# Bias product and near count inside attention's last unit, and router logits with the router's weights stationary

**Profiler page.** One profiled execution on the slowest core, in us unless ns is written; L12 is line 12 of the kernel. 1 busy time (PEld: TensorE's weight loads), 2 busy tenths in 40 slices (PEclk: granted clock), 3 DMA queues, 4 the chain that ended last, 5 costly groups with the idle time before them and its releaser, 6 DMA issues. The chain is left out here.

```text
span 640.3 us, 12373 instructions
## 1 busy us (share of the span) xinstructions
PE 580.2 (91%) x3649; PEld 511.9 (80%) x3650; DVE 522.8 (82%) x1488; ACT 463.6 (72%) x1182; POOL 380.2 (59%) x483
## 2 busy tenths in 40 slices
PE   2779999999999999999999998779989887899983
PEld 2668899999999999999999996667878775688863
DVE  4978998988888988888988889449888876577756
ACT  2659788888888888888888888465666765255550
POOL 5856768856668766677766657165755447044430
PEclk9898999999999999999999999889898969999997
DMA  8863676666866668666666679577658654123317
GB/s 288 230 156 88 180 175 165 148 165 168 210 159 152 164 163 207 161 160 165 165 163 160 153 169 276 165 256 251 214 154 245 88 204 152 59 84 99 98 62 253
DMA packets 59649, 108.44 MB, mean 169 GB/s; under 512 B 10025, under 2 KB 32607, under 8 KB 59327
## 3 DMA queue, kind: packets, MB, share of 16 engines
q1 hardware_dynamic: 57711, 102.53, 59.8%
q0 software_dynamic: 1872, 5.12, 2.3%
HBM read 38.63 MB, written 18.66 MB: 89 GB/s over the span
## 5 line engine op out<-in xcount | busy, mean ns | idle before, releaser
L406 POOL TENSOR_TENSOR sc<-sc,rc 128x128 f32<-128x128 f32 (+3 forms) x256 | 176.3, 720 | 112.6 <-DVE rc L805 112.6
L644 ACT ACTIVATE sc<-sc,nm 128x128 f32<-128x128 f32 (+3 forms) x256 | 140.5, 552 | 0.0
L785 DVE CUSTOM_DVE_ANT_0 sc<-sps,madd 128x512 f32<-128x512 f32 (+3 forms) x256 | 119.5, 486 | 23.4 <-PE sps L522 21.5
L811 DVE TENSOR_TENSOR pl<-tps,ph 128x512 fp32r<-128x512 f32 (+1 forms) x192 | 111.3, 593 | 14.0 <-ACT ph L655 13.7
L522 PE MATMUL sps<-kk,qq 128*128 128x128 f32 (+3 forms) x512 | 106.4, 331 | 2.2 <-DVE mx L785 2.2
L655 ACT ACTIVATE ph<-tps 128x512 fp32r<-128x512 f32 (+1 forms) x192 | 96.4, 520 | 16.1 <-PE tps L537 15.3
L537 PE MATMUL tps<-ident,sc 128*128 128x128 f32 x640 | 94.4, 277 | 7.6 <-DVE pl L811 5.0
L522 PEld LDWEIGHTS sps<-kk,qq 128*128 128x128 f32 x512 | 81.8, 193 | 10.8 <-DVE mx L785 2.8
L537 PEld LDWEIGHTS tps<-ident,sc 128*128 128x128 f32 x640 | 74.4, 142 | 16.1 <-DVE pl L811 6.9
L550 PE MATMUL zps<-ph,vv 128*128 128x512 f32 (+3 forms) x256 | 79.6, 322 | 1.3 <-DVE pl L811 1.3
L550 PE MATMUL zps<-pl,vv 128*128 128x512 f32 (+3 forms) x256 | 73.8, 325 | 0.0
(11 more groups left out here) (194 smaller groups left out, 1388.4 us busy)
## 6 DMA issues: line engine op xcount, KB each, us to landing
kk<-kqt SPq DMA_DIRECT2D x128, 256.0 KB, 4.4
qq<-kqt SPq DMA_DIRECT2D x128, 128.0 KB, 2.4
ww<-in_w SPq DMA_DIRECT2D x18, 512.0 KB, 4.3
zt<-zz SPq DMA_DIRECT2D x32, 256.0 KB, 2.9
zs<-zt SPq DMA_DIRECT2D x8, 1024.0 KB, 6.3
s<-scales SPq DMA_DIRECT2D x1, 3456.0 KB
hb<-rows_in SPq DMA_DIRECT2D x23, 128.5 KB
rows_in<-zero SPq DMA_DIRECT2D x1, 2944.0 KB, 17.0
```

The source lines that it names most:

```text
L406: pool.tensor_tensor(e, e, rc[:, n % NSB, i:i + 1].to_broadcast([P, S_W[i]]), ALU.mult).then_inc(s_nrm, 1)
L644: last = act.activation(e, e, ACT.Exp, bias=nm[:, n % NSB, i:i + 1], scale=SCALE, accum_out=rs[:, n % NSB, i:i + 1])
L785: last = dve.tensor_tensor_reduce(out=sc[:, n % NSB, S_OFF[i]:S_OFF[i] + S_W[i]], in0=sps[:, where, col:col + S_W[i]], in1=madd[:, b, S_OF ...
L811: dve.tensor_tensor(pl[:, n % 2, o:o + w], tps[:, (n + m) % 2, 0:w], ph[:, n % 2, o:o + w].bitcast(F32), ALU.subtract).then_inc(s_pl[m], 1)
```

**Starting point.**

| what | value |
|---|---|
| time, median of 3 | 641.45 us |
| the profiled execution | 642.01 us, span 640.3 us |
| busy: PE, DVE, ACT, POOL | 580.2, 522.8, 463.6, 380.2 us |
| last unit of attention, PE idle ahead of the odd head's first transposes (405.57) | 1.40 us, for POOL's `sc` |
| ahead of the odd head's last transposes (408.88) | 0.85 us, for DVE's `pl` |
| granted clock, 412 to 427 us | 0.82 |
| granted clock, 505 to 530 us | 0.73 |
| chain that ended last, at 420.26 us | DMA wr<-in_wr 6.34 us, then POOL wrl, then POOL below L1330 and DVE tern L1717 in turns |
| chain that ended last, at 514.00 us | PE dps L1402 x12 (logits of the last two tiles) 2.55 us, then the shared expert on PE, ACT and DVE to 550 us |
| DVE waits for the last logits (516.57) | 1.77 us |
| POOL waits for DVE's slots, to 522.84 us | 8.19 us |
| first loads of the scattered rows have landed | 547.75 and 548.26 us; PE takes them at 551.09 us |

**Reference program.**

```python
out = jnp.einsum('bqhd,hdm->bqm', z, W_O) + b_O      # z holds v = ctx @ W_V + b_V
...
mu = jnp.mean(x, axis=-1, keepdims=True)
var = jnp.mean(jnp.square(x - mu), axis=-1, keepdims=True)
h = (x - mu) / jnp.sqrt(var + LN_EPS) * ln_gamma + ln_beta
...
probs = jax.nn.softmax(h @ router_w.T, axis=-1)       # h: 2048 x 256, router_w: 8 x 256
top_prob = jnp.max(probs, axis=-1)
top_idx = jnp.argmax(probs, axis=-1)
```

**Patch.** In attention's last unit PE does the eight bias matmuls in three portions (4, 2, 2) between its other steps, and the count's matmul ahead of the second portion. DVE makes the count early in that unit (`count_near`), and stores it and adds the bias row ahead of its last `z_add`. In the router the weights (8 columns) are stationary and 256 tokens stream, so that a pair of tiles takes 6 matmuls where it took 12; the logits then lie on 8 partitions, and for each batch ACT copies them to SBUF (`logits_out`) and PE transposes them back in four pieces (`logit_columns`). For the last batch a `shared_in` now stands ahead of `counted(3)`.

```diff
             def step(turn, p, last):
                 go = pair(turn, p, last)
+                ending = last and p == NU - 1
...
                 go(scores, 1, ODD, 3)
+                if ending:
+                    pe.wait_ge(early.r_in, 48)
+                    pe.wait_ge(s_lo[V_], at(turn, s_lo[V_], NU))
+                    bias_product(0, 4)
                 go(transposes, 0, ODD, 0)
                 go(transposes, 0, ODD, 1)
                 go(weighted, 0, EVEN)
+                if ending:
+                    pe.wait_ge(s_near, 3)
+                    pe.matmul(sps[:, 0, 0:1], ones[:], nears[:], start=True, stop=True).then_inc(s_count, 1)
+                    bias_product(4, 6)
                 go(queries, 3)
                 go(scores, 2, EVEN, 0)
                 go(transposes, 0, ODD, 2)
+                if ending:
+                    bias_product(6, HP)
...
-            pe.wait_ge(early.r_in, 48)
-            pe.wait_ge(s_lo[V_], at(HQ - 1, s_lo[V_], NU))
-            for g in range(HP):
-                last = pe.matmul(pps[:, 0, 0:D], early.bv[:, g:g + 1].to_broadcast([P, P]), early.wo[:, g, :], start=(g == 0), stop=(g == HP - 1))
-            last.then_inc(early.r_bo, 1)
-            pe.wait_ge(s_near, 3)
-            pe.matmul(sps[:, 0, 0:1], ones[:], nears[:], start=True, stop=True).then_inc(s_count, 1)
...
                 go(probs_low, 0, EVEN, 2)
+                if last and p == NU - 1:
+                    count_near(turn)
...
                 go(probs_low, 1, EVEN, 1)
+                if last and p == NU - 1:
+                    any_near()
+                    bias_row()
                 go(z_add, 0, ODD)
```

`bias_product`, `count_near`, `any_near` and `bias_row` hold the instructions that stood behind the pipeline. The router:

```diff
-                for t in range(2):
-                    cols = slice((2 * q + t) * P, (2 * q + t + 1) * P)
-                    terms = [(hsh, wrh), (hsh, wrl), (hsl, wrh)]
-                    for g, (kt, (v, w)) in enumerate((kt, vw) for kt in range(KT) for vw in terms):
-                        last = pe.matmul(rps[:, q, t, :], v[:, b, kt, cols], w[:, kt, :], start=(g == 0), stop=(g == 2 * len(terms) - 1))
+                cols = slice(q * 2 * P, (q + 1) * 2 * P)
+                terms = [(wrh, hsh), (wrl, hsh), (wrh, hsl)]
+                for g, (kt, (w, v)) in enumerate((kt, wv) for kt in range(KT) for wv in terms):
+                    last = pe.matmul(dps[0:NE, 0, cols], w[:, kt, :], v[:, b, kt, cols], start=(g == 0), stop=(g == 2 * len(terms) - 1))
+                last.then_inc(r_log, 1)
+
+            def logit_columns(b):
+
+                pe.wait_ge(r_ez, ROWS_OUT[b])
+                for t in range(QT):
+                    last = pe.transpose(dps[:, 0, t * NE:(t + 1) * NE], logit_rows[:, t * P:(t + 1) * P], ident[0:NE, 0:NE])
                 last.then_inc(r_log, 1)
...
                 project(t)
+                if t in (8, 12):
+                    logit_columns(t // 4 - 2)
...
+            logit_columns(2)
             shared_in(0, 0)
...
             logits(7)
             weights(16)
+            logit_columns(3)
+            shared_in(0, 2)
             counted(3)
-            shared_in(0, 2)
             weights(17)
...
+            def logits_out(b):
+                act.wait_ge(r_log, 3 * b + 2)
+                act.activation(logit_rows, dps[0:NE, 0, :], ACT.Copy).then_inc(r_ez, 1)
...
                     h_high((t - 3) // 2)
+                if t % 4 == 3 and t >= 7:
+                    logits_out(t // 4 - 1)
...
             size_columns()
+            logits_out(3)
             turned(16)
```

More of the change, by code:

```diff
@@ L573, in first_steps, with bias_product @@
                 go(transposes, 1, EVEN, 1)
+            def bias_product(first, end):
+                for g in range(first, end):
+                    n = pe.matmul(pps[:, 0, 0:D], early.bv[:, g:g + 1].to_broadcast([P, P]), early.wo[:, g, :], start=(g == 0), stop=(g == HP - 1))
+                if end == HP:
+                    n.then_inc(early.r_bo, 1)
             def step(turn, p, last):
                 go = pair(turn, p, last)
+                ending = last and p == NU - 1
                 if turn == 0 and p < 0:
@@ L861, in first_steps, with count_near, any_near, bias_row @@
                     go(probs_low, 1, EVEN, 1)
+            def count_near(turn):
+                dve.wait_ge(s_low, at(turn, s_low, NH - 1))
+                dve.scalar_tensor_tensor(out=near[:], in0=lowest[:], scalar=-W8 * FAR_BELOW, in1=future[:],
+                                         op0=ALU.add, op1=ALU.is_lt).then_inc(s_near, 1)
+                dve.wait_ge(s_near, 2)
+                dve.tensor_reduce(nears[:], near[:].rearrange("p b i -> p (b i)"), AX.X, ALU.add).then_inc(s_near, 1)
+            def any_near():
+                dve.wait_ge(s_count, 1)
+                dve.tensor_scalar(nears[:], sps[:, 0, 0:1], 1.0, None, ALU.min).then_inc(s_near, 1)
+                dve.wait_ge(s_near, 4)
+                dve.tensor_copy(again[:], nears[:])
+            def bias_row():
+                dve.wait_ge(early.r_bo, 1)
+                dve.tensor_tensor(early.rows[:, 0, :], early.rows[:, 0, :], pps[:, 0, 0:D], ALU.add).then_inc(early.r_bv, 1)
             def step(turn, p, last):
@@ L1163, in feed_forward @@
         aps, bps, cps, dps = ps("aps"), ps("bps"), ps("cps"), ps("dps")
+        ROWS_OUT, EXPS_OUT = (1, 3, 5, 6), (2, 4, 7, 8)
+        logit_rows = ysb[0:NE].rearrange("p a d -> p (a d)")
         rps = dps[:, 0, 0:QT * NE].rearrange("p (a t e) -> p a t e", a=2, e=NE)
@@ L1730, in choice @@
                 mxw = mx.rearrange("p (a t o) -> p a t o", a=2, o=1).to_broadcast([P, 2, 2, NE])
-                dve.wait_ge(r_log, 2 * b + 2)
+                dve.wait_ge(r_log, 3 * b + 3)
                 link(dve.tensor_reduce(mx.rearrange("p (a t) -> p a t", a=2), rps, AX.X, ALU.max))
@@ L1742, in chance @@
                 es, em, pr = (tiny[:, b % 2, n] for n in (1, 3, 4))
-                dve.wait_ge(r_ez, b + 1)
+                dve.wait_ge(r_ez, EXPS_OUT[b])
                 dve.tensor_reduce(em, e, AX.X, ALU.max).then_inc(r_link, 1)
```

**After the run.** New time over old: 0.9958, so close to no change.

The kernel with the change took 639.42 us (median of 22 runs, 636.75 to 644.31); the kernel before took 641.67 us beside it (22 runs, 638.76 to 646.3). The ratio is 0.9958, with a 95% interval of 0.9939 to 0.9977: 1.5 to 3.9 us faster. The profiled execution took 638.91 us, with a span of 636.8 us, 3.5 us less than the span before.

A forecast was written before the change was run, and what follows sets the result against it. Bounds: attention's end with its barrier, a ring of POOL's compare and DVE's ternary work, and PE's queue among the last tiles. Attention 0, tile loop nothing, last tiles 0.8: 641.45 - 0.8 = 640.6 us, 8 in 10 between 638.6 and 642.4.

The forecast's parts named there:

- the end of attention is held by the last store, not by the bias product's tail: End of attention: SyncE's queue holds the block to about 417.5 us, so some 0.1 us is freed, not 3.7.
- the router's weights wait behind weight loads whose start doesn't move: After attention: the router's weights, a 6.3 us load POOL waits for, lie behind weight loads whose start stays put.
- four bias matmuls hold the last unit up by some 0.5 us: Attention's last unit: four bias matmuls, against 1.40 us of PE idle, may delay the odd head's transposes some 0.5 us.
- nothing for this half: End of attention: moving the bias product and count into the last unit counted as 0 us.
- the tile loop gains nothing: Tile loop: PE saves perhaps half of its logits, but DVE waits for POOL only, so nothing ends sooner.
- the last logits take 1.3 us for 2.7, and the shared expert's product comes 0.8 us earlier: Last tiles: six matmuls take 1.3 us for 2.7, transposes add 0.5; weights(17) can start about 0.8 us earlier.
- The way to the other side: Last unit held up 0.5 us, four choices delayed about 0.5 us each, PE's clock low longer: 643.5 us; slower 0.17.
- the scattered rows: Behind the last tiles: the scattered rows were said to have 2 to 3 us of slack.

**Why the prediction was right in its direction, and where it missed.**

The forecast was 640.6 us, 0.8 us under the kernel before, with a range of 638.6 to 642.4 us; measured were 639.42 us, inside the range, and a ratio of 0.9958 (0.9939 to 0.9977), so 2.3 us by the medians of runs taken beside each other, and at least 1.5 by the interval. The direction and the half that carries the gain were right, the size was too small by more than half. The sum took PE's clock as given, and PE's clock rose with the change.

**The main cause.** The gain is the router half's: alone it ran at 0.9951 (0.9918 to 0.9983) of the time before, some 3.1 us less, and the attention half alone at 1.0001 (0.9961 to 1.0041). With the router half PE's clock is higher. The median granted clock of whole executions was 0.9625 and 0.964 for the kernel before (32 and 21 runs), 0.9565 for the attention half, 0.956 for it without the bias product, 0.9675 for the whole change, 0.972 for the router half with either order of the last count, 0.967 with only the last batch in the new form, and 0.976 with every logits product done twice (10 to 22 runs each). Among the 32 executions of the kernel before, a straight line through time and clock gives some 3.8 us for each 0.01 of the clock. By it the 0.0095 that the router half has more would be 3.6 us; that is an estimate, and the 3.1 us measured are near it.

Where it shows is behind the tile loop. In the three traces with tokens stationary and 8 streamed columns the granted clock was 0.67 between the last residual sum and the first output product, with 14 us at the low level. In the kernel after it was 0.91 and with the router half alone 0.92 (3.5 us low), with the old order of the last count 0.76 and with only the last batch in the new form 0.77 (10 us low in both), and with the products doubled 1.00. How the form of the logits brings this about isn't shown. In the kernel after and with the router half alone the clock fell about where it fell before, shortly behind six logits matmuls of the new form, and was back before the last six began; and with the same program of PE up to the last logits it fell 5 us after the last residual sum in one execution and 9.6 us after it in another.

How much of the gain is the clock and how much the six matmuls that PE has to do for a pair of tiles where it had twelve, is shown in part. With every logits product done twice, twelve matmuls again, the ratio was 0.9972 (0.9939 to 1.0005): by that number 1.8 of 3.1 us are left, but the interval reaches from no gain to all of it. By the line above its clock alone would have given some 4.5 us (an estimate), so the added matmuls seem to have a price too. The Trainium skill, page "TensorE: Matmul & The Clock Gate", section "What's actually happening", says that PE's default state is throttled and that activity releases the throttle. By that rule work added to PE need not cost its full time, and the traces agree: the doubled products come with a granted clock of 1.00 in that stretch.

**Step: the end of attention is held by the last store, not by the bias product's tail.** Right. The block starts 6.28 to 6.74 us after the last store was issued in five traces with the bias product behind the pipeline, and 6.37 and 6.49 us after it in two that have it inside the last unit. Taking 4.53 us of PE out of the tail shortened nothing by itself. In one execution without any bias product it was 11.71 us, for a reason that isn't known.

**Step: the router's weights wait behind weight loads whose start doesn't move.** Wrong, though it was of little account. These loads are issued behind the last store, and the store moved: with the whole change all of it came 0.9 us earlier.

**Step: four bias matmuls hold the last unit up by some 0.5 us.** Wrong in sign. The transposes started where they did, and PE's clock, which had fallen early in the last weighted product before (2.25 us from its first start to its last end, 1.47 us after), stayed high. From the last store but one to the last store it took 7.6 us in two traces with the filling and 7.8 to 8.6 us in six without it, also when the bias matmuls were left out altogether (8.48 us).

**Step: nothing for this half.** Right in the time, but for a reason that wasn't given. With the attention half alone PE stood idle for 7.91 us between the blocks, where the bias product had kept it busy to within 3.26 us of its first projection; it began that at the low clock, DVE waited 1.32 us for the first tile, and POOL's first compare came 0.15 us later than before although the router's weights had landed 0.92 us earlier. In the trace of the whole change PE was idle as long (7.79 us), but its clock fell to the low level later; DVE waited 0.32 us, and 0.78 us of the lead stayed. In these traces the half is a gain of 0.7 us in the last unit set against a colder start, and the timed runs don't resolve which is larger. That the half makes the start colder isn't shown: with attention as before, and PE idle for only 4.25 us, one trace of the router half has DVE waiting 1.41 us for the first tile as well.

**Step: the tile loop gains nothing.** Right: from POOL's first compare to the last residual sum 76.76 us before and 76.83 us after, 76.5 to 77.0 us in all eight traces, whatever form the logits had. PE was busy for 4.0 us less in it (80.50 and 76.54 us), while DVE and POOL took turns as before.

**Step: the last logits take 1.3 us for 2.7, and the shared expert's product comes 0.8 us earlier.** The mechanism holds, the sizes were too small. 1.3 us supposed the low clock; at the high one the last logits took 0.85 us. The transposes took 0.35 us on the chain, for 0.5 in the sum. DVE's choice started 0.7 us earlier relative to the last residual sum, not where it did, and the last ternary tile behind it came 0.7 us earlier too. PE's transposes of that tile, `weights(17)`, which now wait for nothing else, started 1.5 us earlier relative to that sum, where the forecast had 0.8. Of this only 0.85 us were left at the shared expert's first output product. So that this number is near the 0.8 of the forecast is in part luck. What the sum left out is the clock. Behind the first output product the traces differ too: from the first output product to the routed blocks 26.11 us before, 27.73 us with the attention half alone (a low stretch of some 7 us in it) and 27.57 without the bias product, against 25.4 to 26.2 us in the five traces with the new form. The kernel before lies within the range of the new form there, so two of three traces make this difference.

**The way to the other side** was a clock that stays low longer and hops that delay each choice. The hops from PE to ACT to PE cost nothing in the loop (76.76 and 76.83 us), and the clock went the other way.

**What stays open.** From the first routed block to the end the kernel took 89.21 us before and 87.86 us after. No instruction of that stretch is changed, and yet the three traces with the old form of the logits have 88.7 to 89.8 us there, the five with the new one 86.7 to 89.0 us; the averages lie 1.8 us apart, more than the traces gained between the last residual sum and the first output product. None to three waits for loaded rows stand on their chains: three before, 8.7 us in all, and one after, 3.4 us. Whether the change has a hand in that isn't shown, and it is 1.35 of the 3.5 us by which the two spans differ. The forecast gave the scattered rows 2 to 3 us of slack and counted on nothing behind it. Nor is it shown how much the new place of the last shared product gives: in the old place the router half ran at 0.9962 (0.9931 to 0.9994).

**What to carry to other kernels.**

- When a product of PE has one small side, try the small side stationary and the long one streamed: here that was half the matmuls, each at the same pitch. Look at the granted clock of the windows around it too, not at the number of matmuls alone.
- Work that fills PE's waits can be free or better: the last unit was 0.7 us shorter with eight matmuls put into its gaps. And taking work out of a tail that something else holds (here a store) gains nothing by itself. Ask of each move what PE does just before the next stretch that hangs on it.
- Where single executions of a kernel differ by over 7 us, a trace of each kernel shows mechanisms and no sizes. Put the granted clock of ten or more timed executions of each form beside their times; here it is that, more than any one trace, which speaks for the clock's part.

**What the runs showed of the hardware.**

- The granted clock goes with the time from run to run. Of 32 executions of the kernel before, timed in one call, the eight fastest (638.10 to 640.50 us) had a median granted clock of 0.970, the eight slowest (644.86 to 647.41 us) of 0.9565; the correlation of time and clock was -0.78.
- Matmuls with 128 stationary columns and 8 streamed ones start 111 ns apart at the high clock and 213 ns apart at the low one; those with 8 stationary and 256 streamed ones 115 and 213 ns. One of the new form does the work of two of the old in about the same time, at either level. The weight load took 88 ns for 8 columns and 192 ns for 128. The Trainium skill, page "TensorE: Matmul & The Clock Gate", section "LDWEIGHTS (loading the stationary operand)", makes its time depend on the stationary operand's columns; the traces agree in direction.
- The course of the clock is not settled by the program ahead of it: with the same instructions on PE from the loop to the last logits, it fell 5 us after the last residual sum in one execution and was back 3.5 us later, and in another it fell 9.6 us after that sum and stayed low for 10 us.
- With the logits doubled the clock was 1.00 through a wait of 1.90 us, in one execution; in the kernel that had only its last batch in the new form it fell in such a wait.
